# Zeroing causal probabilities on GpSimd, spreading position tables on TensorE, and a new merged order

**Profile.** One profiled execution on the slowest core, in us unless ns is written; L12 is line 12 of the kernel. 1 busy time (PEld: TensorE's weight loads), 2 busy tenths in 40 slices (PEclk: granted clock), 3 DMA queues, 4 the chain that ended last, 5 costly groups with the idle time before them and its releaser, 6 DMA issues.

```text
span 797.4 us, 15800 instructions
## 1 busy us (share of the span) xinstructions
PE 700.7 (88%) x5760; PEld 612.2 (77%) x5760; DVE 414.7 (52%) x1072; ACT 320.2 (40%) x731; POOL 149.6 (19%) x251
## 2 busy tenths in 40 slices
PE   7468899899999999999999979986977999999990
PEld 4347778778878878878878858775867999999990
DVE  1362565875775875785785763536341222222214
ACT  3304435435535525535535514423432444444430
POOL 5030010111211210310310200311053112212110
PEclk8659899989999989999999975787978999999996
DMA  7964232233232224224223236654031111111117
GB/s 127 180 135 88 54 94 28 66 84 39 81 88 35 81 60 63 81 65 58 81 71 51 71 84 176 200 151 139 16 134 49 43 42 41 43 41 42 41 36 242
DMA packets 45823, 65.75 MB, mean 82 GB/s; under 512 B 7352, under 2 KB 34651, under 8 KB 45491
## 3 DMA queue, kind: packets, MB, share of 16 engines
q1 hardware_dynamic: 41955, 56.93, 30.5%
q0 software_dynamic: 3792, 7.81, 3.0%
HBM read 25.40 MB, written 11.05 MB: 46 GB/s over the span
## 4 chain that ended last, share of the span: by engine, by line
PE 66%; DVE 14%; issue 5%; DMA 5%; SPq 4%; ACT 3%; POOL 2%; DVEq 0%; ACTq 0%; POOLq 0%
PE ps L2199 9%; PE ps L2182 6%; PE ps L2183 6%; PE ps L1848 5%; PE ps L1849 5%; PE ps L2063 4%; DVE max_rows_a L1273 3%; PE ps L1892 3%; PE ps L1958 3%; PE ps L2011 3%; PE ps L1973 3%; PE ps L2082 2%; PE ps L2104 2%; PE ps L1934 2%; PE ps L1961 2%
## 5 line engine op out<-in xcount | busy, mean ns | idle before, releaser
L2182 PE MATMUL ps<-rows_t,w_tile 97*128 97x128 f32 x468 | 92.0, 278 | 1.3 <-DVE rows_t L1528 1.3
L2183 PE MATMUL ps<-rows_t,w_tile 96*128 96x128 f32 x468 | 91.4, 277 | 0.0
L2199 PE MATMUL ps<-w_exp,hid_t 128*128 x468 | 86.9, 337 | 3.4 <-issue 1.9
L2199 PEld LDWEIGHTS ps<-w_exp,hid_t 128*128 128x128 f32 x468 | 78.3, 196 | 5.7 <-issue 5.7
L1519 DVE COPY w_tile<-w_exp 96x768 f32 x39 | 21.9, 562 | 108.9 <-PE ps L2183 106.4
L2182 PEld LDWEIGHTS ps<-rows_t,w_tile 97*128 97x128 f32 x468 | 74.0, 194 | 2.0 <-DVE rows_t L1528 1.6
L909 ACT ACTIVATE probs_a<-ps 98x392 f32<-98x392 f32 x96 | 48.4, 504 | 61.2 <-PE ps L1961 60.3
L2183 PEld LDWEIGHTS ps<-rows_t,w_tile 96*128 96x128 f32 x468 | 71.7, 193 | 0.0
L702 POOL DMA_INDIRECT y_dram<-y_out,tile_x x39 | 37.4, 960 | 143.0 <-DVE y_out L1536 139.8
L1346 DVE TENSOR_REDUCE max_b<-ps 128x3 f32<-128x384 f32 x96 | 47.7, 548 | 23.1 <-PE ps L2082 22.5
L1934 PE MATMUL ps<-ks_a,q_rows_a 128*98 128x196 f32 x192 | 37.4, 328 | 23.2 <-DVE max_rows_a L1273 13.3
(11 more groups left out here) (245 smaller groups left out, 1587.5 us busy)
## 6 DMA issues: line engine op xcount, KB each, us to landing
w_exp<-in_e_w SPq DMA_DIRECT2D x16, 576.0 KB
s_q<-staged_a SPq DMA_DIRECT2D x64, 96.0 KB
ks_a<-staged_a SPq DMA_DIRECT2D x32, 192.0 KB, 3.4
qs_b<-staged_b SPq DMA_DIRECT2D x32, 192.0 KB, 3.0
ks_b<-staged_b SPq DMA_DIRECT2D x32, 192.0 KB, 3.3
tile_x<-xs_dram SPq DMA_DIRECT2D x39, 97.0 KB, 2.0
w_exp<-y_dram SPq DMA_DIRECT2D x8, 384.0 KB, 5.7
x_in<-in_x SPq DMA_DIRECT2D x8, 192.0 KB, 3.3
```

The costliest lines, as they stand in the source:

```text
L2182: pe.matmul(dst, w1_tile[t % 2][:, 0, cols], rows_t[t % 2][:, 0, :], start=True, stop=False)
L2183: ins = pe.matmul(dst, w1_tile[t % 2][0:DC, 1, cols], rows_t[t % 2][0:DC, 1, :], start=False, stop=True)
L2199: ins = pe.matmul(TILE_Y[:, 0:D], hid_t[t % 2][:, f, :], w_exp[:, bass.ds(e, 1), 2 * MLP + f * D:2 * MLP + (f + 1) * D].rearrange("p e d - ...
```

**Timings so far.**

| what | us |
|---|---|
| median of three executions (798.9 to 807.12) | 801.58 |
| the profiled execution, its own time | 799.21 |
| span of that execution in the trace | 797.4 |
| TensorE busy (share of the span) | 700.7 (88%) |
| VectorE, ScalarE, GpSimd busy | 414.7, 320.2, 149.6 |
| from 0 to 50 us: TensorE busy, DMA share, granted clock | 29.55, 0.91, 0.69 |
| from 50 to 100 us: TensorE busy, DMA share, granted clock | 43.23, 0.36, 0.80 |
| from 340 to 390 us (in the steps): TensorE, VectorE, ScalarE, GpSimd busy | 47.62, 32.96, 23.98, 9.33 |
| from 490 to 540 us: TensorE busy, granted clock | 45.93, 0.74 |
| GpSimd's addition over 128x384 float32, mean of one | 1.010 |

**Task.**

```python
# layer 0: windows of 14 x 14 (N = 196 keys), 12 heads of 16
attn = einsum('bqc,bkc->bqk', q * scale, k)
attn = attn + rel_h[:, :, :, :, None] + rel_w[:, :, :, None, :]   # tables rel_pos_h, rel_pos_w
x = shortcut + softmax(attn) @ v @ proj_w + proj_b
x = x + gelu(layer_norm(x) @ fc1_w + fc1_b) @ fc2_w + fc2_b
# layer 1: T = 256 tokens, 12 heads of 16
score = einsum('bhtd,bhsd->bhts', Q, K) / 16
score = where(tril(ones((T, T))), score, -inf)
t = t + (softmax(score) @ V) @ lin_w.T + lin_b
t = t + sum over the two chosen experts e of gate_e * (gelu(ln(t) @ w1[e] + b1[e]) @ w2[e] + b2[e])
```

**Change tried.**

`mask_k` and its 96 mask products (12 heads, 8 images) are gone: `scores_b` starts its bank itself, the later keys' scores go through ScalarE's exponential, and `keep_b` on GpSimd sets them to zero with two `affine_select` instructions of 128 x 256 for each pair of heads, between the exponentials and `values_b`, which is now a piece of its own in the order. `mask_q` stays.

The position tables come from HBM in compact form (16 rows and 64 columns for each half instead of four copies of 16 rows), and TensorE spreads them with a block matrix `spread` in three products; ScalarE and VectorE take them from PSUM. ScalarE (two halves) and VectorE (one piece) write the key rows of `ks_a` that two DMAs wrote, and the rows of `ks_b` are copied later by DMA from `ks_a`. The short filling products of TensorE in the first steps are placed anew, and the merged orders of all engines are new. The lists for SyncE, ScalarE, VectorE, `drain` and `last` are cut here.

```diff
         mask_q = sb("mask_q", [P, 2, P], BF16)
-        mask_k = sb("mask_k", [P, 2, P], BF16)
         ident16 = sb("ident16", [P, P], BF16)
...
+            spread = sb("spread", [P, P])
...
 
             return (dst[0:DC], src[0:DC]), (dst[DC:DC + 1], src[DC:DC + 1])
 
-        def each_slot(dst, src, n):
-
-            return tuple((dst[r + REL:r + SLOT, :, :].bitcast(F32), src[0:SLOT - REL, 0:n].unsqueeze(1).to_broadcast(
...
                        *rows_and_bias(w_qkv_a[:, :, 2 * D:3 * D], a["w_qkv_a"][:, :, 2 * D:3 * D]))
 
-        rel_loads = tuple((dst[s + r:s + r + HD], a["rel_tables"][s:s + HD, at]) for dst, at in (
-            (rel_raw, slice(0, 24)), (rel_rest, slice(24, 2 * WS))) for s in (0, SLOT) for r in range(0, SLOT, HD))
-        mid_loads = ((slot_rows[:, 0:KEYS], a["slot_rows"][REL:SLOT]), (mask_pixels, a["slot_rows_q"][MAXROW + 1:SLOT]),
-                     (pad_bias[:, :], a["k_bias"].rearrange("(h d) e -> d h e", d=HD)), (v_bias, a["v_bias"]))
-        row_loads = ((qs_a[MAXROW + 1:SLOT, :, :].bitcast(F32), slot_rows[0:SLOT - MAXROW - 1, KEYS:KEYS + TOK].unsqueeze(
-                          1).to_broadcast([SLOT - MAXROW - 1, HEADS, TOK])),
-                     *each_slot(ks_a, slot_rows, KEYS))
+        rel_loads = (*((slot_rows[r + REL:r + SLOT], a["slot_rows"][r + REL:r + SLOT]) for r in (0, SLOT)),
+                     *((rel_raw[s:s + HD], a["rel_tables"][s:s + HD, :, s:s + SLOT]) for s in (0, SLOT)))
+        mid_loads = ((pad_bias[:, :], a["k_bias"].rearrange("(h d) e -> d h e", d=HD)),
+                     (mask_pixels, a["slot_rows_q"][MAXROW + 1:SLOT]), (v_bias, a["v_bias"]))
+        row_loads = ((qs_a[MAXROW + 1:SLOT, :, :].bitcast(F32), pixel_rows.unsqueeze(1).to_broadcast(
+                          [SLOT - MAXROW - 1, HEADS, TOK])),)
 
         def by_packs(dst, src):
 
...
 
-        mlp_loads = (*each_slot(ks_b, slot_rows, TOK), *by_packs(w_out_a, a["w_out_a"]), (w_fc1[:, :, :], a["w_fc1"]), (b_fc1[:, :], a["b_fc1"]),
+        mlp_loads = (*((ks_b[r + REL:r + SLOT, :, :].bitcast(F32), ks_a[r + REL:r + SLOT, :, 0:TOK].bitcast(F32))
+                       for r in (0, SLOT)), *by_packs(w_out_a, a["w_out_a"]), (w_fc1[:, :, :], a["w_fc1"]), (b_fc1[:, :], a["b_fc1"]),
                      (w_fc2[:, :, :], a["w_fc2"]), (b_fc2[:, :], a["b_fc2"][:, 0:D]))
...
         def _(gp):
             gp.memset(ident16[:, :], 0.0).then_inc(fill_set, 1)
+            gp.memset(spread[:, :], 0.0)
+            gp.memset(rel_raw, 0.0).then_inc(fill_set, 1)
...
                                  b_fc2[:, :].unsqueeze(1).to_broadcast([P, 2, D]), ALU.add).then_inc(x2b_done, 1)
+
+            def keep_b(p):
+
+                def go(i):
+                    gp.wait_ge(pr_b, HEADS * i + 2 * p + 2)
+                    for k in range(2):
+                        part = probs_b[:, p % 3, :, k * TOK:k * TOK + P]
+                        ins = gp.affine_select(part, part, [[0, 2], [1, P]], ALU.is_ge, 0.0, base=0, channel_multiplier=-1)
+                    ins.then_inc(kept_b, 1)
+                return go
 
...
                     rstds("m")(i)
-                for i in d:
-                    scatter(i)
-                for i in c:
+                for i in c:
+                    keep_b(0)(i)
+                    keep_b(1)(i)
+                    keep_b(2)(i)
+                    keep_b(3)(i)
+                    keep_b(4)(i)
+                    keep_b(5)(i)
                     rstds("g")(i)
                     blank_rows(i)
 
...
 
+            def spread_tables(i):
+
+                if i == 0:
+                    ac.wait_ge(fill_set, 2)
+                    ac.wait_ge(ident_in, IDENT_IN)
+                    for s in (0, SLOT):
+                        ins = ac.copy(spread[s:s + HD, s:s + SLOT].rearrange("p (n c) -> p n c", c=HD),
+                                      ident[s:s + HD, s:s + HD].unsqueeze(1).to_broadcast([HD, SLOT // HD, HD]))
+                    ins.then_inc(rel_set, 1)
+
             def tables_high(i):
 
                 if i == 0:
-                    ac.wait_ge(rel_in, REL_IN)
+                    ac.wait_ge(spread_ps, 1)
                     ac.wait_ge(tables_clear, 1)
                     for s in (0, SLOT):
                         rows = slice(s, s + REL)
-                        for to, cols, raw in table_blocks(s, rows):
-                            ac.activation(rel_w[rows, to, cols], raw, ACT.Copy)
-                        ac.activation(rel_w[rows, 0:WS, s:s + REL], rel_raw[rows, 0:WS, s:s + REL], ACT.Copy
-                                      ).then_inc(rel_set, 1)
+                        for first, at, part in ((0, s + REL, SPREAD_H), (WS, s + REL + WS, SPREAD_W)):
+                            ac.activation(rel_w[rows, first:first + WS, at:at + WS],
+                                          part[rows].rearrange("p (t k) -> p t k", k=WS), ACT.Copy)
+                        ac.activation(rel_w[rows, 0:WS, s:s + REL], SPREAD_Q[rows].unsqueeze(1).to_broadcast(
+                            [REL, WS, REL]), ACT.Copy).then_inc(rel_set, 1)
+
+            def key_rows(half):
+                def go(i):
+                    if i == 0:
+                        ac.wait_ge(rel_in, REL_IN)
+                        heads = slice(half * PAIRS, (half + 1) * PAIRS)
+                        ac.activation(ks_a[REL:SLOT, heads, :], slot_rows[REL:SLOT].unsqueeze(1).to_broadcast(
+                            [SLOT - REL, PAIRS, KEYS]), ACT.Copy).then_inc(key_rows_set, 1)
+                return go
 
             def pad_values(i):
 
                 if i == 0:
                     ac.wait_ge(mid_in, MID_IN)
-                    for dst, src in zip(win_order(slot_rows[0:SLOT - MAXROW - 1, KEYS:].unsqueeze(1)),
-                                        window_pieces(yx(mask_pixels.unsqueeze(1)))):
-                        ac.activation(dst[:, 0].bitcast(F32R), src[:, 0], ACT.Copy)
-                    ac.activation(slot_rows[:, 0:KEYS].bitcast(F32R), slot_rows[:, 0:KEYS], ACT.Copy).then_inc(rows_set, 1)
+                    for dst, src in zip(win_order(pixel_rows.unsqueeze(1)), window_pieces(yx(mask_pixels.unsqueeze(1)))):
+                        ins = ac.activation(dst[:, 0].bitcast(F32R), src[:, 0], ACT.Copy)
+                    ins.then_inc(rows_set, 1)
                     ac.wait_ge(values_set, 1)
                     for t in (2, 3):
                         ins = ac.copy(v_a[:, t, :, 0:HD], v_bias.rearrange("p (h d) -> p h d", h=HEADS))
...
                 if i == 0:
                     dv.wait_ge(rel_in, REL_IN)
+                    dv.tensor_copy(ks_a[SLOT + REL:P, :, :], slot_rows[SLOT + REL:P].unsqueeze(1).to_broadcast(
+                        [SLOT - REL, HEADS, KEYS])).then_inc(key_rows_set, 1)
+
+            def tables_low(i):
+
+                if i == 0:
+                    dv.wait_ge(spread_ps, 1)
                     dv.wait_ge(tables_clear, 1)
                     for s in (0, SLOT):
                         rows = slice(s + REL, s + SLOT)
-                        for to, cols, raw in table_blocks(s, rows):
-                            ins = dv.tensor_copy(rel_tmp[rows, to].bitcast(F32R), raw)
-                        after(ins)
-                        for to, cols, raw in table_blocks(s, rows):
-                            ins = dv.tensor_tensor(rel_w[rows, to, cols], raw, rel_tmp[rows, to], ALU.subtract)
+                        after(dv.tensor_copy(rel_tmp[rows].bitcast(F32R), BANK_C[rows, 0, 0:TABS]))
+                        for first, at, part, low in ((0, s + REL, SPREAD_H, 0), (WS, s + REL + WS, SPREAD_W, TABS // 2)):
+                            ins = dv.tensor_tensor(rel_w[rows, first:first + WS, at:at + WS],
+                                                   part[rows].rearrange("p (t k) -> p t k", k=WS),
+                                                   rel_tmp[rows, low:low + TABS // 2].rearrange("p (t k) -> p t k", k=WS),
+                                                   ALU.subtract)
                         ins.then_inc(rel_set, 1)
 
             def masks_set(i):
 
                 if i == 0:
-                    dv.wait_ge(masks_loaded, 16)
+                    dv.wait_ge(late_in, LATE_IN)
                     dv.tensor_copy(ident16[:, :], ident[:, :])
                     masks = masks_in.rearrange("p (m a k) -> p m a k", m=2, a=2)
-                    dv.tensor_copy(mask_q[:, :, :], masks[:, 0])
-                    dv.tensor_copy(mask_k[:, :, :], masks[:, 1]).then_inc(dve_set, 1)
+                    dv.tensor_copy(mask_q[:, :, :], masks[:, 0]).then_inc(pads_masks_set, 1)
 
             def norm_stats(i, k, src):
 
...
 
-            def fill(products):
+            def fill(products, bank=ps[0][:, 0, 2 * P:]):
+
+                n = bank.shape[1] // P
+                for _ in range(products):
+                    pe.matmul(bank.rearrange("p (a k) -> p a k", a=n), ident16[:, :],
```

(252 more changed lines are left out.)

310 lines of the change are left out of this document (138 added, 172 removed).

**Effect.** Slower: a run takes 1.8% more time than it did.

The changed kernel takes 813.30 us (median of 4 executions, 811.55 to 813.67); the kernel before takes 800.24 us (median of 4, 794.12 to 807.12). The ratio is 1.0185, with a 95% interval of 1.0122 to 1.0248: slower by about 13 us, where 779 us were forecast.

What follows compares the result with a forecast made beforehand. TensorE was taken to set the pace in the steps, busy 47.62 of 50 us. Sum: 801.6 - 15 (`mask_k`) + 2 (selects) - 10 (start) = 779 us, range 765 to 793 us.

Steps and rivals of the forecast that it cites:

- the selects fit because GpSimd has the time: In the steps: GpSimd busy only 9.33 of 50 us, so it can take selects of 0.7 us each, 65 us in all.
- most of it stays hidden: Selects before `values_b`: it stands some products later than the last exponential, so only 2 us are charged.
- The slower case that was named: GpSimd's selects on the chain before `values_b` in every pair: 65 us come on, 25 go, about 842 us; chance of slower 0.05.
- 15 us for the score pass's masks: Score pass: both mask products hold 4% of the chain, 32 us; removing `mask_k` saves half, some 15 us.
- 10 us from compact position tables and from key rows that idle engines write: Start: the first attention no longer waits for the key-row broadcast landing at 43.75 us; 10 us gained.
- position rows and VectorE's maxima: Start: what the scores would wait for once tables and key-row broadcast are off the way; no separate size.
- a gain or loss of 1 or 2 us: New order and better placed filling, where the clock was 0.69 to 0.80: 1 or 2 us more gained, or as much lost.

**Why the prediction was wrong.**

- **What made the kernel slower.** GpSimd's list is worked off in order, and in `drain` the change puts three of the six pairs' selects behind another image's four scatters. TensorE's second `values_b` waits for them, 3.35 us in the trace, and runs at half clock (granted clock 0.50) behind the wait. With the scatters moved behind the selects, and nothing else changed, the kernel took 805.04 us against 813.30. With masks everywhere and selects in `drain` alone it took 810.08 us, against 800.81 with masks and no selects at all. By the ratios to the kernel before, the first pair says 8.2 us (give or take 6) and the second 8.6 (give or take 8). In the traces, the stretch in which the wait falls is 5.2 and 6.6 us longer for it. So that one place in GpSimd's list makes 5 to 9 us of a loss of 13 us by the medians, or 15 by the ratio of 1.0185.
- **Where the rest of `drain` and `last` comes from.** With masks in place of selects and all else of the change, the new order made `drain` 3.5 us shorter than before and `last` 4.8 us longer in the traces. So most of the 7.2 us by which `last` is longer in the changed kernel is the new order, and with the selects in `last` alone it took 59.5 us, no longer than without any (59.7). `drain` was 9.6 us longer again in the changed kernel (73.7 against 64.1). Of these, 5.2 us lie ahead of its selects, in image 6's row maxima, which took 17.0 us at a granted clock of 0.58 instead of 11.8 at 0.94. With the selects in `drain` alone they took 17.1 us, although the instructions up to there were those of the kernel with masks and no selects. So this part is a clock that stayed low for longer, and why it did is not shown.
- **Where the forecast looked.** It said that the selects fit because GpSimd has the time, and charged 2 us for what shows of them. GpSimd did have the time: a select took 0.42 us rather than the 0.7 us that was estimated, all of them 37.9 us rather than 65, and in the steps they made a difference of 1.2 us between two traces (360.7 against 359.5). The step that failed is "most of it stays hidden": it was read from an average load in the steps and not checked in `drain`, where the list has scatters between the selects and TensorE waits for them. In place of 2 us, the kernel with selects measured 1.7% or 13.6 us (give or take 6) above the kernel with masks and the same new orders, although it has the gain of the removed masks in it. The slower case that was named, a select on the chain for every pair and 842 us, was the right mechanism in all places instead of one.
- **A wait costs more than its length.** TensorE's granted clock stood at 1.00 while it waited and at 0.50, the lower of its two levels (1.2 and 2.4 GHz), from 515.0 to 521.8 us in the kernel after. With the selects in `drain` alone, 11.82 us of TensorE work at 0.65 stood where the undelayed kernel had 7.45 at 1.00. The Trainium skill, "TensorE: Matmul & The Clock Gate", section "HAM oscillation — how this bites in real kernels", describes waits for DMA that send the array back to its lower clock, so that the work behind them starts slow; the trace agrees, for a wait on another engine.
- **The removed products were worth 3 us, not 15.** The forecast took 15 us for the score pass's masks, half of both masks' share of the chain. The kernel before with those products left out and nothing in their place took 796.64 us, a ratio of 0.9962 [0.9929, 0.9996], which is 3.0 us (0.3 to 5.7). A product of 0.28 us that overlaps its neighbour counts on the chain for more than it adds: the next one starts 0.03 to 0.04 us later. This term was mis-sized five times over.
- **The start gained 2 us at the first attention, and nothing clear at its end, instead of 10.** The forecast expected 10 us from compact position tables and from key rows that idle engines write instead of a DMA broadcast. That broadcast, which landed at 43.75 us, is gone, and the first scores move only from 43.88 to 42.19 us. The chain of the kernel after names the new limit (start us, us, what):

```profile
6.63 3.58 DMA probs_a<-in_rel_tables
10.23 8.67 DVE ks_a L1226
18.91 1.37 issue
20.27 0.70 DVE staged_a L1283
...
40.25 1.90 DVE q_rows_a L1306 x3
42.19 0.98 PE ps L2011 x4
```

  VectorE's copy of the key rows is now on the way of everything that VectorE does for the first queries, and it was slowed next to GpSimd (last section). But this is not what kept the 10 us away: where the copy took 5.37 us instead of 10.01, the first scores came at 38.99 us and image 1's first scores, the end of the start, at 96.8 us all the same (96.9 in the kernel after). With the former start that end came at 97.9 us in the kernel before and at 95.3 in the one without the mask products. The error was to take a gain at the first scores for a gain of the kernel. The forecast named what would be waited for next, position rows and VectorE's maxima, without pricing it.
- **The new order was counted as a gain or loss of 1 or 2 us, and that held in sum.** With masks in place of selects, the new orders together with the new start took 800.81 us, a ratio of 1.0015 [0.9967, 1.0062]. By stages it is the sum of a gain in `drain` and a loss in `last`, so the small sum is in part luck.
- **What stays open.** With the scatters moved away 805.04 us remain, some 4 us over the 800.81 us without selects; the ranges of the two (801.14 to 810.94 and 796.98 to 805.15) overlap. The removed masks should also have given their 3 us back. In the trace with the scatters moved, of an execution of 809.77 us, `drain` is 4.0 us and `last` 6.4 us longer than with masks and no selects, `last` at a granted clock of 0.72 instead of 0.80. The old lists in the last two stages, with selects and with the scatters between them as in the change, took 802.24 us, although TensorE waited 7.4 us for GpSimd there. In its trace `drain` is as slow as in the changed kernel (75.2 and 73.7 us) and `last` 5.6 us shorter; what else makes up the 11 us between the medians was not taken apart.

**What to carry to other kernels.**

Before work moves to an engine with spare time, read that engine's list in every stage, the last ones above all: what stands ahead of the new link there, and what the waiting engine has to do meanwhile. A product's duration and its share of the chain are upper bounds on a full TensorE; the spacing of the starts is the better guide to what its removal is worth. A pause of TensorE can cost its length and then slow products behind it: here 3.2 us of waiting made the stretch 6.6 us longer. A stage that comes out slower in a trace may have been slowed ahead of the change, so look at the clock of the work that did not change before the difference is put down to the work that did.

**What the runs showed of the hardware.**

VectorE's copy of the key rows (32 partitions x 5,424 elements, float32 to float32r) had two durations in kernels that do the same up to there. In the kernel after it began at 10.23 us and took 10.01 us, next to GpSimd's memsets:

```profile
10.23 10.01 DVE L1226 CAST ks_a<-hid 32x5424 fp32r<-32x5424 f32 x1 [4.12 <-DMA probs_a<-in_rel_tables]
```

```profile
9.22 1.23 POOL L639 COPY x_tw<-xt_a 97x196 f32<-97x196 f32 x6 [3.81 <-ACT xt_a L820]
10.39 3.09 POOL L610 MEMSET rel_w<- 128x3584 f32 x1
13.41 1.39 POOL L611 MEMSET v_a<- 128x1536 f32 x1
14.73 2.67 POOL L612 MEMSET q_rows_a<- 128x3078 f32 x1
```

With the scatters moved (a change much later in the program) it took 5.37 us, and GpSimd's copies and its first memset gave way instead:

```profile
L1226 DVE CAST ks_a<-hid x1: 5372/5372/5372, 10.3 to 10.3; 32x5424 fp32r<-32x5424 f32 x1
```

```profile
9.28 6.41 POOL L639 COPY x_tw<-xt_a 97x196 f32<-97x196 f32 x6 [4.06 <-ACT xt_a L820]
15.63 3.08 POOL L610 MEMSET rel_w<- 128x3584 f32 x1
```

GpSimd's six copies take 6.41 us in one case and 1.23 us in the other, and its memsets are as fast in either. When VectorE got through, one of GpSimd's copies took 5.39 us, as long as VectorE's whole copy. When GpSimd got through, VectorE's copy ended at 20.24 us, 2.84 us after GpSimd's last memset (14.73 + 2.67 = 17.40 us). The first scores came at 42.2 us in the one case and at 39.0 us in the other. The Trainium skill, "SBUF — State Buffer", section "SBUF: two separate sides", says that GpSimd and some VectorE instructions, among them those in a mode with two ports, contend for one pair of ports under an exclusive lock, which the first to start holds for its whole instruction. GpSimd's rows agree with a lock rather than with a shared rate. VectorE's leave it open: the 2.84 us behind the last memset are less than the 5.37 us of the other case, so that VectorE may have done a part of its copy between GpSimd's instructions.
